# Forming the last batch's head matrix one stage earlier on the matmul queue of a fused conv, text and attention kernel

## The chip, the cores and the metric

One core of a Trainium2 chip runs the whole program. The metric is the device time of one execution in microseconds (us); lower is better. The kernel before took 3228.45 us (median of three runs, 3218.06 to 3231.32).

A core has five engines that run side by side and wait for each other through semaphores: PE multiplies matrices (and transposes, as a multiplication with the identity), DVE (vector) and ACT (scalar) work on tiles element by element, POOL (GpSimd) does the rest, and SP issues DMAs. Each engine executes its own list in order. PE writes only to PSUM (`PS`, eight banks); DVE and ACT read it there.

## The reference, cut to what matters

A gated convolution over 16 images (3136 tokens each) and a six-layer text encoder (77 tokens each) give `h`, 16 batches of 3213 tokens of 64 channels. Then comes a linear attention, and after it a mixture of experts. The change lies in the attention:

```python
b, n, c = x.shape
xn = rmsnorm(x, g_pre)
q, k, v = jnp.split(xn @ w_qkv, 3, axis=-1)      # 4 heads of 32
# mem_kv: 4 more keys and values, put ahead of k and v
q = softmax(q, axis=-2) * SCALE
k = softmax(k, axis=-1)
context = einsum('bhdn,bhen->bhde', k, v)
out = einsum('bhde,bhdn->bhen', context, q)
out = rmsnorm(out @ w_out + b_out, g_out)
return out + x
# h = h + attention(layernorm(h)), then the experts on layernorm(h)
```

The kernel does not form `out` per head. It normalises the 128x128 context of a batch, masks it to its four diagonal blocks (`CN`), transposes it (`CT`) and multiplies it with `w_out`: the head matrix `MM`, 128x73, which with the queries gives `out @ w_out` at once (and the router's numbers in nine more columns).

## The kernel before

Three stages follow one another: convolution and text (to about 1395 us), attention (to about 2440 us), experts. The change is in the second alone.

**Turns.** The attention is a software pipeline, written out by hand in `batch()` of each engine. One turn `b` does three things at once: it prepares batch b+1 (`pre`: mean, centring, normalising, transposing X, and the bound for the keys), projects batch b to q, k and v and sums its context (`grp`), and finishes batch b-1 (`post1`: head matrix, outputs, residual, statistics) and b-2 (`post2`: routing to experts, slots). Turns -1 to 17 exist; those with `post1`, where the change acts, are turns 1 to 16. Turns 2 to 13 are the body of a loop of two turns, so at the start of every even turn from 4 PE jumps back. Turn 15 has no `pre`, turn 16 neither `pre` nor `grp`.

**Groups.** In a turn the 27 chunks of 119 tokens go in seven groups g = 0 to 6. Group 0's projections are already made at the end of the turn before (`project_first`, `project_keys`). What stands at g = 0:

- DVE: `XG` (L1430), `rden`, `CN` (L1433) from the finished context; `queries` of group 0 (L1395 to L1410: maximum, sum of the exponentials, difference, reciprocal, and `QN`); then the sum over X of the next batch (`FS<-X`, L1463), its scaling (L1464), the copy `CT` of the transposed context (L1467), the centring `XC` (L1474), and `MM` (L1478), for which DVE waits until PE has multiplied.
- PE: transposes `CN` (L843), projects group 1 (24 matmul rows `WQ,XNT`), multiplies the memory keys and values (`VM,EMT`) and sums the context of group 0 (`V,EK`), multiplies `CT` with `w_out` (`wout_s,CT`), and transposes the last `QN` of the batch before (L811). Then comes group 2.
- ACT: when group 1 is projected, `V` and `EK`, then the exponential `QE` of group 0, seven squares of rows of batch b-2 (`SQ<-ROW,ms`), the copy `QT`, and at g = 1 the square of the centred X (`SQ<-XC`).

At g = 1 DVE does `queries` of group 1, in which `qsum` (L1399) waits for `QE` of group 0; then `vv3` (L1470), which waits for the last of ACT's squares of rows, and the sum over the square of XC (L1481), which waits for `SQ<-XC`. Its result goes through a chain of small steps to `rr`, by which XN (L1452) and so the transposes for the next batch are made. POOL scatters the rows of batch b-2 by index and raises `vv3` to a power (L1177).

All matmuls go through one helper (L539), all of ACT's operations through another (L936), so their rows are told apart by their tiles.

Of the kernel before, what the change touches and what calls it, by code (L numbers as in the profile page):

```python
# [26 lines left out]
P = 128  # L27
# [41 lines left out]
CX = C + E + 1  # L69
# [7 lines left out]
def early_fusion(nc, x_pad, x_txt, pos_ids, tw1, tb1, tw2, tb2, tw3, tb3, emb, iw, pw, ln1w, ln1b, ln2w, ln2b,  # L77
# [9 lines left out]
    with ExitStack() as ctx:  # L87
# [6 lines left out]
        PS = ctx.enter_context(nc.psum_tensor("PS", [P, 8, 512], F32))  # L94
# [23 lines left out]
        wout_s = sb("wout_s", [P, CX])  # L118
# [413 lines left out]
        def _(pe):  # L532
# [5 lines left out]
            def mm(o, w, r, start=True, stop=True):  # L538
                return nc.tensor.matmul(o, w, r, start=start, stop=stop)  # L539
# [298 lines left out]
            def batch(b, par, grp=True, pre=True, post1=True, post2=True):  # L838

                for g in range(NG):  # L840
                    if post1 and g == 0:
                        wait_first(z["p_cn"], b)
                        nc.tensor.transpose(PS[:, TA, 0:P], CN[:, :], ident[:, :]).then_inc(z["p_ct"], 1)  # L843
                    if grp and g + 1 < NG:
                        project(b, par, g + 1)
                    if post2 and g == 3:
                        pe.wait_ge(z["p_rt"], b - 1)
                        mm(PS[0:CP, TB, 0:E], TRI[:, :], RT[:, :], start=True, stop=False)
                        mm(PS[0:CP, TB, 0:E], ONES[0:CP, :], CR[:, :], start=False, stop=True).then_inc(z["p_tri"], 1)
                    if pre and 2 <= g < 6:  # L850
                        if grp:
                            pe.wait_ge(z["q_trc"], NG * b + g - 1)
                        wait_first(z["f_xn"], b + 2)
                        turn_x(g - 2)
                    if post1 and 1 <= g < 3:
                        outputs(b, par, 2 * g - 2)
                    if pre and 4 <= g < 6:
                        if g == 4 and post2:
                            pe.wait_ge(z["p_slot"], b - 1)
                        if g == 4 and post1:  # L860
                            pe.wait_ge(z["p_yb"], 4 * b)
                        keys(b + 1, 1 - par, 2 * g - 8)
                    if pre and g == 6:
                        project_first(b + 1, 1 - par)

                    if grp and g == 0:
                        pe.wait_ge(z["f_emc"], b + 1)
                        mm(PS[:, CTX, 0:HID + 1], EMT[par][:, :], VM[:, :], start=True, stop=False)
                    if grp:
                        if g >= 3:  # L870
                            gate_x(par, g)
                        context(b, par, g)
                    if post1 and g == 0:
                        pe.wait_ge(z["p_ctc"], b)
                        mm(PS[:, TA, 0:CX], CT[:, :], wout_s[:, :]).then_inc(z["p_m"], 1)
                    if pre and 2 <= g < 6:
                        pe.wait_ge(z["f_trc"], TURNS * (b + 1) + g - 1)
                    for bq, pq, gq in lagged(b, par, g, 1, grp, post1):
                        turn_q(bq, pq, gq)
                    if pre and g == 6:  # L880
                        pe.wait_ge(z["f_nk"], b + 2)
                        mm(PS[0:2, TA, 0:P], NKP[:, :], ident[:, :]).then_inc(z["f_nkr"], 1)
                    if post1 and 1 <= g < 3:
                        outputs(b, par, 2 * g - 1)
                    if pre and 4 <= g < 6:
                        keys(b + 1, 1 - par, 2 * g - 7)
                    if pre and g == 6:
                        pe.wait_ge(z["f_wrow"], b + 2)
                        project_keys(b + 1, 1 - par)
                        wait_first(z["f_em"], b + 2)  # L890
                        nc.tensor.transpose(PS[0:MEM, TB, 0:P], EM[:, :], ident[:, :]).then_inc(z["f_emt"], 1)
# [307 lines left out]
        def _(dve):  # L1199
# [218 lines left out]
            def batch(b, par, grp=True, pre=True, post1=True, post2=True, h=0):  # L1418
# [6 lines left out]
                for g in range(NG):  # L1425
# [30 lines left out]
                    if pre and g == 2:  # L1456
                        cp.after(ve.reciprocal(FX[1 - par][:, :], rr[:, CH:2 * CH]))
                        dve.wait_ge(z["f_xs"], b + 2)
                        ve.tensor_tensor(FX[1 - par][:, :], FX[1 - par][:, :], XS_[1 - par][:, 0, :], ALU.mult
                                         ).then_inc(z["f_fy"], 1)  # L1460
                    if pre and g == 0:
                        dve.wait_ge(x_in[1 - par], 16 * (h + par + 1))
                        cp.after(ve.reduce_sum(fs[:, :], X[1 - par][:, :, :], AX))  # L1463
                        cp.after(ve.tensor_scalar(fs[:, :], fs[:, :], -1.0 / C, None, ALU.mult))  # L1464
                    if post1 and g == 0:
                        dve.wait_ge(z["p_ct"], b)
                        ve.tensor_copy(CT[:, :], PS[:, TA, 0:P]).then_inc(z["p_ctc"], 1)  # L1467
                    if post2 and g == 1:
                        dve.wait_ge(z["p_v2s"], b - 1)
                        ve.tensor_scalar(vv3[:, :], vv3[:, :], 1.0 / C, LN_EPS, ALU.mult, ALU.add  # L1470
# [249 lines left out]
```

## Time and profile before

| | |
|---|---|
| median of three runs | 3228.45 us (3218.06 to 3231.32) |
| profiled execution, its own time | 3220.7 us |
| its span, first to last instruction | 3218.8 us |
| busy over the span: PE, DVE, ACT, POOL | 83%, 67%, 55%, 42% |
| one turn in the middle of the stage | 61.6 us |
| mean granted clock of PE over the span | 0.866 |

The profile covers one execution. Besides the totals it has the start and length of every instruction, how long its engine was idle before it, and who ended that idle time ("<-"). A row `[4.50 <-PE PS L539]` reads: the engine stood idle 4.50 us, until PE wrote PS at L539. "issue" is idle time for which the profile names no releaser; it can be a wait that is executed as an instruction of its own. `PEclk` is the granted share of PE's clock: 1.00 is 2.4 GHz, 0.50 is 1.2 GHz. "x" is the number of instructions merged into a row.

### The profile page before, as it was taken

How to read it: one execution, taken by the hardware profiler on the slowest of the kernel's cores; microseconds unless marked ns; L12 is line 12 of the kernel's file. 1: busy time of each engine (PE TensorE's matmuls, PEld its weight loads, DVE VectorE, ACT ScalarE, POOL GpSimd, SP SyncE). 2: the span in 40 equal slices, each digit the busy share in tenths (PEclk: the TensorE clock that was granted, in tenths of full speed). 3: DMA queues.
4: the chain of work that ended last, by engine and by line, in shares of the span. 5: the costliest groups of instructions: out<-in, count | busy, mean ns of one | idle time of the engine just before them, and what ended most of it. 6: DMA issues, size and time to landing. Idle time of an engine off the chain costs nothing.

```text
span 3218.8 us, 60678 instructions
## 1 busy us (share of the span) xinstructions
PE 2658.4 (83%) x18391; PEld 1726.0 (54%) x18391; DVE 2162.8 (67%) x4880; ACT 1758.5 (55%) x4217; POOL 1344.3 (42%) x1191
## 2 busy tenths in 40 slices
PE   5998989989989989859888888888860778887875
PEld 3655656656656656537676676676650333333332
DVE  4665656656656566547888888878851677777775
ACT  2544444445444444426666667667651776776674
POOL 1001001010010010000377767777778577777777
PEclk9998989989989899868778778778765898999897
DMA  2222212212222222110111211211111111111110
GB/s 71 74 75 59 74 56 76 78 52 75 74 59 74 67 65 76 54 36 19 41 36 46 47 32 34 46 29 28 37 16 22 33 43 42 52 37 35 52 29 16
DMA packets 199832, 158.10 MB, mean 49 GB/s; under 512 B 104627, under 2 KB 178042, under 8 KB 199691
## 3 DMA queue, kind: packets, MB, share of 16 engines
q1 hardware_dynamic: 162379, 139.66, 15.8%
q0 software_dynamic: 37312, 16.67, 2.8%
q8 instruction: 75, 1.23, 0.2%
q14 instruction: 66, 0.54, 0.1%
HBM read 95.74 MB, written 74.37 MB: 53 GB/s over the span
## 4 chain that ended last, share of the span: by engine, by line
issue 38%; PE 27%; POOL 20%; DVE 9%; DMA 4%; ACT 1%; POOLq 1%; DVEq 0%; SPq 0%; ACTq 0%
PE PS L539 24%; POOL slots_scratch L1162 14%; POOL out L1192 4%; DMA out<-OE,IDX 4%; PE PS L608 2%; POOL strs L1143 1%; DVE QT L1626 1%; DVE QT L1623 1%; DVE QT L1620 1%; DVE QT L1625 1%; DVE QT L1616 1%; DVE OE L1627 1%; PE PS L589 1%; DVE QT L1622 1%; POOL rr L1177 1%
## 5 line engine op out<-in xcount | busy, mean ns | idle before, releaser
L1192 POOL DMA_INDIRECT out<-OE,IDX x512 | 537.8, 1050 | 175.5 <-issue 138.1
L1162 POOL DMA_INDIRECT slots_scratch<-ROW,SLOT x432 | 543.7, 1259 | 129.6 <-issue 129.6
L936 ACT ACTIVATE S<-PS,b2c 128x448 f32<-128x448 f32 (+1 forms) x560 | 314.3, 630 | 152.6 <-PE PS L539 152.6
L1152 POOL COPY XB<-XNt 77x64 f32 x96 | 50.7, 528 | 739.7 <-PE PS L539 715.0
L539 PE MATMUL PS<-WQ,XNT 64*119 64x128 f32 x2592 | 311.0, 347 | 19.7 <-issue 0.4
L539 PE MATMUL PS<-H,w2c 64*128 64x224 f32 (+1 forms) x2240 | 310.1, 403 | 13.1 <-ACT S L936 13.1
L539 PEld LDWEIGHTS PS<-WQ,XNT 64*119 64x119 f32 x2592 | 230.8, 221 | 109.3 <-PE PS L539 72.2
L1243 DVE SCALAR_TENSOR_TENSOR TS<-S,PA 128x448 f32<-128x448 f32 x448 | 264.9, 614 | 21.5 <-ACT S L936 18.5
L539 PE MATMUL PS<-HE,W2E 128*64 128x504 f32 x512 | 275.8, 666 | 0.4 <-ACT HE L936 0.4
L539 PE MATMUL PS<-TS,w3c 128*64 128x224 f32 (+1 forms) x2240 | 256.1, 362 | 9.0 <-DVE TS L1243 9.0
L1143 POOL TENSOR_TENSOR strs<-st,halfneg 77x16 f32<-77x16 f32 x13 | 39.7, 3053 | 499.7 <-DVE st L1219 499.7
L1323 DVE TENSOR_TENSOR KX<-XT,hmask 64x616 f32<-64x616 f32 x96 | 76.1, 793 | 251.8 <-ACT XT L936 248.8
L539 PEld LDWEIGHTS PS<-H,w2c 64*128 64x128 f32 (+1 forms) x2240 | 196.7, 192 | 77.2 <-issue 55.0
L919 PE MATMUL PS<-ident,RX 126*128 126x126 f32 x512 | 85.1, 292 | 181.5 <-DVE RX L1602 181.3
L539 PE MATMUL PS<-PA,w1c 128*64 128x224 f32 (+1 forms) x1792 | 220.2, 366 | 5.5 <-DVE XS L1352 3.5
L936 ACT ACTIVATE RX<-R 126x64 f32<-126x64 f32 x516 | 184.8, 431 | 72.8 <-DMA R<-slots_scratch 71.6
L539 PEld LDWEIGHTS PS<-TS,w3c 128*64 128x64 f32 (+1 forms) x2240 | 139.5, 135 | 117.9 <-issue 88.7
L936 ACT ACTIVATE HE<-PS,B1E 128x504 f32<-128x504 f32 x256 | 160.4, 677 | 33.2 <-PE PS L539 28.7
L936 ACT ACTIVATE H<-PS,b1c 128x224 f32<-128x224 f32 x112 | 50.0, 447 | 231.3 <-PE PS L539 230.6
L936 ACT ACTIVATE SQ<-ROW,ms 119x64 f32<-119x64 f32 x432 | 143.5, 335 | 54.8 <-DVE ms L1572 54.8
L539 PEld LDWEIGHTS PS<-PA,w1c 128*64 128x64 f32 (+1 forms) x1792 | 108.6, 135 | 112.3 <-issue 88.7
L1170 POOL TENSOR_TENSOR rr<-vv,halfneg 119x27 f32<-119x27 f32 x16 | 74.7, 4671 | 216.4 <-DVE vv L1549 216.3
(226 smaller groups left out, 5781.2 us busy)
## 6 DMA issues: line engine op xcount, KB each, us to landing
PA<-in_x_pad SPq DMA_DIRECT2D x224, 145.0 KB, 2.9
PB<-in_x_pad SPq DMA_DIRECT2D x224, 116.0 KB, 2.7
R<-slots_scratch SPq DMA_DIRECT2D x129, 133.9 KB
slots_scratch<-zeros SPq DMA_DIRECT2D x96, 178.5 KB, 2.7
X<-h_scratch SPq DMA_DIRECT2D x16, 803.2 KB
out<-ROW SPq DMA_DIRECT2D x16, 803.2 KB
h_scratch<-OT SPq DMA_DIRECT2D x112, 112.0 KB, 1.9
out<-OE,IDX POOLq DMA_INDIRECT x512
```

Source lines behind the costliest of these rows:

```text
L539: return nc.tensor.matmul(o, w, r, start=start, stop=stop)
L589: last = nc.tensor.transpose(PS[0:TP, 5, 256 + P * r:256 + P * r + P], MT[:, r::2], ident[:, :])
L608: last = nc.tensor.transpose(PS[0:SEQ, 6 + s, o:o + SEQ], PR[:, s, o:o + SEQ], ident[0:SEQ, 0:SEQ])
L919: last = nc.tensor.transpose(PS[:, q % 2, SP_ * k4:SP_ * k4 + SP_], RX[q % 2][:, k4, :, :].rearrange("p a c -> p (a c)"), ident[0:SP_, 0:SP_])
L936: return nc.scalar.activation(o, i, f, **kw)
L1143: gp.tensor_tensor(strs[:, :], st2[:, :], halfneg[0:SEQ, 0:NB], ALU.pow).then_inc(z["ln_pow"], 1)
L1152: gp.tensor_copy(XB[q][:, :], XNt[:, bass.ds(k * 4 + q, 1), :].rearrange("p o c -> p (o c)"))
L1162: gp.indirect_dma_start(out=slots_d[:, :], out_offset=bass.IndirectOffsetOnAxis(ap=SLOT[par][:, j:j + 1], axis=0), in_=ROW[par][:, j, :], ...
L1170: gp.tensor_tensor(rr2[:, :], vv2[:, :], halfneg[0:CP, 0:CH], ALU.pow).then_inc(z["p_pow"], 1)
L1192: gp.indirect_dma_start(out=out_rows, out_offset=bass.IndirectOffsetOnAxis(ap=IDX[q][:, k4:k4 + 1], axis=0), in_=OE[q][:, k4, :], in_offse ...
L1243: ve.scalar_tensor_tensor(TS[0:m, c, :].rearrange("p (r w) -> p r w", w=HW), S[0:m, c, :].rearrange("p (r w) -> p r w", w=HW), 1.0, views( ...
L1323: ve.tensor_tensor(KX[:, :, :], bc(XT[:, :].unsqueeze(1), [C, HEADS, SEQ]), bc(hmask[:, :].unsqueeze(2), [C, HEADS, SEQ]), ALU.mult).then_ ...
```

## The change

Two blocks are put elsewhere; nothing is added or dropped. PE's product of `CT` and `w_out` (waiting for the copy, `p_ctc`) is put directly behind the projections of group 1, ahead of the memory product and the context of group 0. DVE's copy `CT` (waiting for PE's transpose, `p_ct`) is put ahead of the sum over X and its scaling.

```diff
@@ PE, batch() @@
                     if grp and g + 1 < NG:
                         project(b, par, g + 1)
+                    if post1 and g == 0:
+                        pe.wait_ge(z["p_ctc"], b)
+                        mm(PS[:, TA, 0:CX], CT[:, :], wout_s[:, :]).then_inc(z["p_m"], 1)
                     if post2 and g == 3:
...
                         context(b, par, g)
-                    if post1 and g == 0:
-                        pe.wait_ge(z["p_ctc"], b)
-                        mm(PS[:, TA, 0:CX], CT[:, :], wout_s[:, :]).then_inc(z["p_m"], 1)
                     if pre and 2 <= g < 6:
@@ DVE, batch() @@
+                    if post1 and g == 0:
+                        dve.wait_ge(z["p_ct"], b)
+                        ve.tensor_copy(CT[:, :], PS[:, TA, 0:P]).then_inc(z["p_ctc"], 1)
                     if pre and g == 0:
                         dve.wait_ge(x_in[1 - par], 16 * (h + par + 1))
                         cp.after(ve.reduce_sum(fs[:, :], X[1 - par][:, :, :], AX))
                         cp.after(ve.tensor_scalar(fs[:, :], fs[:, :], -1.0 / C, None, ALU.mult))
-                    if post1 and g == 0:
-                        dve.wait_ge(z["p_ct"], b)
-                        ve.tensor_copy(CT[:, :], PS[:, TA, 0:P]).then_inc(z["p_ctc"], 1)
```

On PE, at g = 0 of a turn in the loop (`WQ,XNT` is the projection of group 1, `V,EK` the context of group 0, `wout_s,CT` the moved product, `ident,QN` the transposes of the last group of the batch before):

```order
 L539 MATMUL PS<-NKR,ONER 119x512
 L539 MATMUL PS<-WQ,XNT 119x128 x12
+L539 MATMUL PS<-wout_s,CT 128x73
 L539 MATMUL PS<-VM,EMT 128x129
 L539 MATMUL PS<-V,EK 128x129 x4
-L539 MATMUL PS<-wout_s,CT 128x73
 L811 MATMUL PS<-ident,QN 128x119 x3
 L539 MATMUL PS<-NKR,ONER 119x512
```

The product has moved past the memory product and the four context products; what follows behind them is as it was.

On DVE, at g = 0 of turn 1 (the later turns differ only by instructions of the loop's counters; the lines of the changed kernel are three higher for the sum and four lower for the copy):

```order
 L1406 RECIPROCAL rq<-qsum 119x12
 L1410 TENSOR_TENSOR QN<-QE,rq 119x384
-L1463 TENSOR_REDUCE FS<-X 119x27
-L1464 TENSOR_SCALAR FS<-FS 119x27
-L1467 COPY CT<-PS 128x128
+L1463 COPY CT<-PS 128x128
+L1466 TENSOR_REDUCE FS<-X 119x27
+L1467 TENSOR_SCALAR FS<-FS 119x27
 L1474 TENSOR_TENSOR XC<-X,FS 119x1728
 L1478 TENSOR_TENSOR MM<-PS,bout_s 128x73
```

The copy stands first and the sum and its scaling behind it; `XC` and `MM` keep their places. The order on ACT, POOL and SP is the same in both kernels.

## Rows read from the trace of the kernel before

**Rows 1.** The page: busy time, share of the span, instructions.

```profile
PE 2658.4 (83%) x18391; PEld 1726.0 (54%) x18391; DVE 2162.8 (67%) x4880; ACT 1758.5 (55%) x4217; POOL 1344.3 (42%) x1191
```

**Rows 2.** Waits of DVE, 1478 to 2380 us: total, times, longest.

```profile
DVE MM L1478 <- PE PS L539: 74.7, 15, 8.0
DVE CR L1531 <- PE PS L539: 3.5, 6, 0.7
```

**Rows 3.** Groups of instructions by line: busy us, mean ns | idle before.

```profile
L539 PE MATMUL PS<-wout_s,CT 128*128 128x73 f32 x32 | 8.8, 380 | 1.1 <-DVE CT L1467 1.1
```

**Rows 4.** Timeline of DVE, turn 6: start us, length us, [idle before].

```profile
1782.74 0.56 DVE L1410 TENSOR_TENSOR QN<-QE,rq 119x384 f32<-119x384 f32 x1
1783.22 1.95 DVE L1463 TENSOR_REDUCE FS<-X 119x27 f32<-119x1728 f32 x1
1785.19 0.18 DVE L1464 TENSOR_SCALAR FS<-FS 119x27 f32<-119x27 f32 x1
1785.84 0.29 DVE L1467 COPY CT<-PS 128x128 f32<-128x128 f32 x1 [0.46 <-PE PS L843]
1786.04 1.95 DVE L1474 TENSOR_TENSOR XC<-X,FS 119x1728 f32<-119x1728 f32 x1
1793.50 0.23 DVE L1478 TENSOR_TENSOR MM<-PS,bout_s 128x73 f32<-128x73 f32 x1 [5.51 <-PE PS L539]
...
1794.25 0.68 DVE L1399 TENSOR_REDUCE qsum<-QE 119x16 f32<-119x512 f32 x1
...
1796.50 1.94 DVE L1481 TENSOR_REDUCE vv<-SQ 119x27 f32<-119x1728 f32 x1
```

**Rows 5.** Timeline of PE, turn 6.

```profile
1785.28 0.45 PE L843 MATMUL PS<-ident,CN 128*128 128x128 f32 x1 [2.47 <-issue]
...
1790.31 0.79 PE L539 MATMUL PS<-VM,EMT 4*128 4x129 f32 x2
...
1792.92 0.54 PE L539 MATMUL PS<-wout_s,CT 128*128 128x73 f32 x2
```

**Rows 6.** Timeline of ACT, turn 6.

```profile
1790.43 0.60 ACT L936 ACTIVATE V<-PS 119x512 f32<-119x512 f32 x1 [3.81 <-PE PS L539]
...
1791.40 0.63 ACT L936 ACTIVATE QE<-QS 119x512 f32<-119x512 f32 x1
...
1793.91 0.34 ACT L936 ACTIVATE SQ<-ROW,ms 119x64 f32<-119x64 f32 x1
...
1794.59 1.64 ACT L936 ACTIVATE SQ<-XC 119x1728 f32<-119x1728 f32 x1
```

**Rows 7.** Timeline of DVE and of ACT, turn 5, the same place.

```profile
1730.53 0.23 DVE L1478 TENSOR_TENSOR MM<-PS,bout_s 128x73 f32<-128x73 f32 x1 [4.50 <-PE PS L539]
...
1733.52 1.95 DVE L1481 TENSOR_REDUCE vv<-SQ 119x27 f32<-119x1728 f32 x1
...
1731.61 1.64 ACT L936 ACTIVATE SQ<-XC 119x1728 f32<-119x1728 f32 x1
```

**Rows 8.** Timeline of DVE and PE later in turn 6.

```profile
1812.52 0.69 DVE L1399 TENSOR_REDUCE qsum<-QE 119x16 f32<-119x512 f32 x1 [0.62 <-ACT QE L936]
...
1815.56 0.17 DVE L1531 TENSOR_TENSOR CR<-CR,RT 119x8 f32<-119x8 f32 x1 [0.58 <-PE PS L539]
...
1839.33 1.03 PE L811 MATMUL PS<-ident,QN 119*128 119x119 f32 x4 [4.48 <-issue]
```

**Rows 9.** Timeline of PE and DVE later in turn 5.

```profile
1758.86 0.60 PE L811 MATMUL PS<-ident,QN 119*128 119x119 f32 x4 [1.04 <-DVE QN L1410]
...
1768.54 1.15 DVE L1416 TENSOR_REDUCE KM<-PS 128x1 f32<-128x952 f32 x1 [2.91 <-PE PS L539]
```

**Rows 10.** Busy us (x) of PE, PEld, DVE, ACT, POOL; PEclk; DMA: five low stretches.

```profile
1480.00:1500.30 20.30, 19.27 (x99) 15.82 (x99) 15.91 (x34) 7.80 (x14) 0.00 (x0) 0.50 0.00 1
...
1715.50:1732.40 16.90, 14.51 (x66) 10.34 (x66) 10.46 (x21) 11.63 (x51) 11.51 (x10) 0.50 0.29 62
1759.90:1773.30 13.40, 13.29 (x51) 8.73 (x53) 10.05 (x10) 4.15 (x12) 11.03 (x9) 0.50 0.29 77
1780.30:1804.00 23.70, 20.80 (x104) 17.01 (x104) 16.94 (x38) 12.31 (x42) 13.90 (x9) 0.50 0.14 29
2323.10:2343.30 20.20, 15.50 (x72) 11.08 (x74) 9.77 (x28) 12.79 (x62) 12.04 (x11) 0.50 0.24 47
```

**Rows 11.** Timeline of DVE, turn 15.

```profile
2348.67 0.69 DVE L1399 TENSOR_REDUCE qsum<-QE 119x16 f32<-119x512 f32 x1 [4.23 <-ACT QE L936]
```

## The prediction
> **What bounds the kernel now.** I read the page first [rows 1]: PE is busiest, DVE next, and no engine is full, so the chain has to be followed from engine to engine inside the stage. Then the waits of DVE over the turns [rows 2]: 74.7 us in 15 waits stand before `MM`, about 5 us a turn. It is the longest wait of DVE and the one that the change aims at. Then the timelines of one even turn (turn 6, from 1779.9 us) and one odd turn (turn 5, from 1718.3), engine by engine, asking at each wait whether the next engine in the chain was held up by it.
>
> The chain over two turns is this. PE starts turn 6 after its loop's jump, at 1785.28 [rows 5], and from there has no gap above 0.25 us until it waits 4.48 us for DVE's last `QN`, before 1839.33 [rows 8]. DVE in turn 6 is brought back to PE's time twice after `MM`: it waits 0.62 us for `QE` at 1812.52, which ACT can make only behind PE's projections, and 0.58 us for PE at 1815.56 [rows 8]. Only from there to the end of the turn does DVE set the pace. In turn 5 DVE works without a gap from `MM` at 1730.53 [rows 7] until PE waits 1.04 us for it at 1758.86; then PE is late, and DVE waits 2.91 us at 1768.54 [rows 9]; from there DVE leads to the end.
>
> **The change on PE.** Nothing is added. The moved product is a pair of matmul rows, 32 rows of 0.38 us in all [rows 3], 0.54 us for the pair in turn 6 [rows 5]. It goes in at 1790.31, where `VM,EMT` stands now, in place of 1792.92. `VM,EMT` and the context of group 0 come about 0.4 us later (the pair's start to the next row's), and the transposes of `QN` behind them come when they came. ACT's copy `QT` needs those and is behind its squares of rows anyway. The copy `CT` is done at 1786.13 by the same times as now [rows 4], 4.2 us before PE wants it, so the new wait on PE costs nothing. If the copy came after 1790.3, every us would be a us of PE with projections of group 2 and the outputs queued behind it.
>
> **The change on DVE.** PE's transpose of `CN` starts at 1785.28 and `CT` 0.56 us later [rows 4, 5]; that is PE's time and stays. DVE is ready after `QN`, at about 1783.2, and now stands idle until 1785.84, where before it did the sum over X and then waited 0.46 us. The sum (1.97 us to its scaling) and the scaling (about 0.2) follow from 1786.04, so `XC` starts at 1788.2 in place of 1786.04 and ends at 1790.2. That is 2.2 us later and costs nothing: `MM` can't start before the product, at 1790.31 + 0.58 (the distance of product and `MM` now) = 1790.9, and ACT comes to the square of XC at 1794.59 [rows 6]. In turn 5 the wait for the transpose is short and `XC` is later by less.
>
> So `MM` starts at 1790.9 and not at 1793.50: 2.6 us off a wait of 5.51. What is late next? Directly behind `MM` stands the maximum of group 1 (0.60 us), then `qsum`, which waits for `QE`. ACT starts `V` when PE has projected group 1, at 1790.43, and `QE` ends at 1791.40 + 0.63 = 1792.03 [rows 6]. `qsum` therefore starts at 1792.06 in place of 1794.25: 2.2 us are left. From `qsum` to L1481, the sum over the square of XC, it is 2.25 us [rows 4], so DVE would be there at 1794.3. But L1481 waits for `SQ<-XC`, and ACT works without a gap from `V` through `QE`, seven squares of rows (the last at 1793.91) and `QT` to `SQ<-XC`, which ends at 1794.59 + 1.64 = 1796.23 [rows 6]. None of these five steps starts earlier by the change, since the first waits for PE's projections. L1481 starts at 1796.26 in place of 1796.50. **Of 2.6 us, 0.24 are left.** Turn 5 gives the same: `SQ<-XC` ends at 1731.61 + 1.64 = 1733.25, L1481 started at 1733.52 [rows 7]. The distance is 0.18 to 0.27 us in all of turns 1 to 14. What DVE did between was work that ended just in time; now it will wait about 0.4 us at `qsum` and 2 us at L1481. All that comes of group 1 (the `rr` chain, XN, the transposes of X) hangs on L1481. `vv3` does come 2 us sooner, with POOL's power behind it, but POOL is busy 42% [rows 1] and holds up nobody there.
>
> **The sum.** In the six even turns from 4 to 14 (six waits at L1531 in [rows 2], that of turn 6 in [rows 8]) the 0.24 us are lost in DVE's waits for PE. In the eight others of turns 1 to 14 they pass on: 8 x 0.24 = 1.9 us. In the odd turns PE comes 0.24 us sooner out of its wait at 1758.86, just ahead of the low stretch from 1759.9, and 0.24 us later into full clock at 1804 [rows 10] if those borders stay in time; at half clock that is 0.12 us won and 0.12 given back. Turn 15 has no square of XC, and there DVE waits 4.23 us for `QE` after its `MM` [rows 11], which eats the whole of it. In turn 16 nothing stands between the two places on PE. Total: 2 us less. The profiled execution took 3220.7 us, so it would take 3218.7; it lies 0.24% under the median, from which I count: 3228.45 - 2 = 3226 us.
>
> **Bounds.** The smallest cost of the moves is zero gain, 3228: a pair period held by PE alone. The largest is 2.2 us in each of the 14 turns, if nothing behind `qsum` bound (rival 1). I take the value near zero, since the rows that bind stand next to the moved ones.
>
> **Rivals.**
>
> *1. The whole earlier `MM` arrives (30 us faster).* 14 turns x 2.2 us = 30.8 us: 3198. The wait in [rows 2] speaks for it. Against it: L1481 behind ACT's chain, and the waits in [rows 8] for half the turns, which alone would halve it to 15 us. ACT's seven squares would have to be out of the way. The Trainium skill, Perfetto Trace Analysis, Optimization Strategy, says to find the gaps of the engine one optimises for and let what blocks them start sooner or end faster; followed for DVE's largest gap it gives this rival. The rows agree that the gap closes; they don't agree that the time follows. Chance 0.05.
>
> *2. PE's clock stays up in the odd turns (about 19 us faster).* At 1759.9 the granted clock goes from 1.00 to 0.50 (2.4 to 1.2 GHz) for 13.4 us [rows 10], right behind PE's 1.04 us wait [rows 9]. In that stretch PE is late for the key bound, and DVE waits 2.91 us. If the wait, shortened by 0.24 us, no longer brings the clock down, this goes, with the 0.24: 3.15 us in each of the six odd turns that have this fall (3 to 13), 19 us, 3209. For it: an idle time just before. Against it: 0.8 us of idle time stays, and the waits before the low stretches from 1715.5 and 1780.3 are not touched. It decides at the row that now reads 1.04. The Trainium skill, TensorE: Matmul & The Clock Gate, HAM oscillation, has it that idle gaps of PE let the clock drop and the next work starts cold; the rows here agree in kind (the low stretch follows the wait). Chance 0.09.
>
> *3. The clock comes back later (12 to 24 us slower).* The product leaves its place at 1792.92, and the context moves by 0.4 us within the low stretch from 1780.3 to 1804 [rows 10]. Low stretches after a turn's start are not all equal: 16.9 us in turn 5, 20.3 in turn 1, 20.2 in turn 15. So a difference of 3.4 us is seen with like work. If the changed mixture makes turns 2 to 14 rise as much later, PE loses 3.4 / 2 = 1.7 us in each turn in which it leads: seven even turns 12 us, all fourteen 24 us; 3240 to 3252. For it: unequal stretches. Against it: PE does the same rows, without a gap, in both orders. It decides from a low stretch of turn 6 that ends at 1807 and not at 1804. Chance 0.07.
>
> *4. The new order misses.* If `XC` ended after the product (0.7 us of cover in turn 6), `MM` would be later by the rest; with rows of 1.95 us that don't vary, this stays under 0.5 us a turn and is hidden by the same wait at L1481. It is within the forecast.
>
> **How the numbers follow.** Forecast 0.79, rival 1 0.05, rival 2 0.09, rival 3 0.07. About 0.5%, 16 us, is what a measurement of this kernel can tell from no change. Faster: rivals 1 and 2, 0.14. Slower: the upper half of rival 3 and a little unseen, 0.05. Same 0.81. The forecast's own range, with the spread of the runs before (3218 to 3231), is 3217 to 3232. To hold 8 in 10 with the cases beside it I take 3208 (rival 2) to 3238.
>
> **What would show it.** In the profile after: the wait before `MM` falls from 5.5 to about 0.7 us in turn 6 (1790.2 to 1790.9); new idle time before `CT` of about 2.5 us in even turns from turn 4; a new wait of about 0.4 us before `qsum` and of about 2 us before L1481, put down to ACT, fourteen times; the waits before L1531 a little longer; the turn at 61.4 us as now. I am wrong if L1481 starts more than 0.3 us earlier after the turn's first row (ACT's chain was not fixed), if the low stretch at 1760 is gone (rival 2), or if those at the turns' starts are longer (rival 3).

## The result and the profile after

The changed kernel took 3205.82 us (median of four runs, 3200.14 to 3207.09), the kernel before 3226.95 on the same chip (four runs, 3218.06 to 3231.32): ratio 0.9935, interval 0.991 to 0.9959. Repeated in twelve runs on another occasion (below) it was 3206.6 against 3216.79: 0.9973, 0.9959 to 0.9987. So it is faster, by 10 to 21 us, where I forecast 2. In the five later comparisons, on several chips, the median of the kernel before, over 22 to 29 runs each, was 3216 to 3222; so the four runs of the first may have lain high, and with them the 3228.45 from which I counted.

The page, answering to [rows 1]:

```profile
PE 2637.1 (82%) x18391; PEld 1705.8 (53%) x18391; DVE 2164.8 (68%) x4880; ACT 1760.6 (55%) x4217; POOL 1348.5 (42%) x1191
```

DVE and ACT work as long as before; PE is 21.3 us less busy with the same instructions. The same work at another clock, then: the median of the mean granted clock is 0.870 over the twelve runs of the changed kernel and 0.863 over the 23 of the kernel before beside them. The windows of turns 2 to 13 (start of `XG` in turn 2 to that in turn 14; columns as in [rows 10]), before and after:

```profile
1537.20:2271.20 734.00, 644.85 (x4489) 498.36 (x4489) 605.78 (x1248) 477.54 (x1499) 510.36 (x333) 0.78 0.17 38
```

```profile
1536.80:2256.20 719.40, 621.68 (x4488) 478.04 (x4488) 606.52 (x1248) 479.43 (x1500) 511.90 (x331) 0.80 0.17 39
```

14.6 of the 15.1 us between the two spans lie here, and the granted clock is higher. The waits of DVE over the same stretch as [rows 2], after:

```profile
DVE vv L1481 <- ACT SQ L936: 26.5, 14, 2.2
DVE MM L1478 <- PE PS L539: 24.9, 16, 5.5
...
DVE CT L1463 <- PE PS L843: 19.2, 14, 3.2
```

`MM` waits 24.9 us in place of 74.7, and two new waits take its place: `CT` for PE's transpose and, fourteen times, L1481 for ACT. Turn 6 (it now starts at 1774.81), DVE, answering to [rows 4]:

```profile
1781.46 0.29 DVE L1463 COPY CT<-PS 128x128 f32<-128x128 f32 x1 [3.25 <-PE PS L843]
1781.67 1.94 DVE L1466 TENSOR_REDUCE FS<-X 119x27 f32<-119x1728 f32 x1
1783.65 0.20 DVE L1467 TENSOR_SCALAR FS<-FS 119x27 f32<-119x27 f32 x1
1783.88 1.96 DVE L1474 TENSOR_TENSOR XC<-X,FS 119x1728 f32<-119x1728 f32 x1
1787.07 0.23 DVE L1478 TENSOR_TENSOR MM<-PS,bout_s 128x73 f32<-128x73 f32 x1 [1.24 <-PE PS L539]
...
1788.08 0.69 DVE L1399 TENSOR_REDUCE qsum<-QE 119x16 f32<-119x512 f32 x1 [0.18 <-ACT QE L936]
...
1792.44 1.95 DVE L1481 TENSOR_REDUCE vv<-SQ 119x27 f32<-119x1728 f32 x1 [1.87 <-ACT SQ L936]
```

PE and ACT there, answering to [rows 5] and [rows 6]:

```profile
1780.98 0.45 PE L843 MATMUL PS<-ident,CN 128*128 128x128 f32 x1 [2.90 <-issue]
...
1786.33 0.70 PE L539 MATMUL PS<-wout_s,CT 128*128 128x73 f32 x2
1786.96 0.80 PE L539 MATMUL PS<-VM,EMT 4*128 4x129 f32 x2
```

```profile
1786.45 0.60 ACT L936 ACTIVATE V<-PS 119x512 f32<-119x512 f32 x1 [4.57 <-PE PS L539]
...
1790.77 1.63 ACT L936 ACTIVATE SQ<-XC 119x1728 f32<-119x1728 f32 x1
```

This is the forecast's picture for DVE: the product stands ahead of `VM,EMT`, `MM` comes directly behind it, and `SQ<-XC` ends at 1792.40, where L1481 starts. In turn 5, answering to [rows 7]:

```profile
1726.02 0.24 DVE L1478 TENSOR_TENSOR MM<-PS,bout_s 128x73 f32<-128x73 f32 x1 [1.54 <-PE PS L539]
...
1731.38 1.95 DVE L1481 TENSOR_REDUCE vv<-SQ 119x27 f32<-119x1728 f32 x1 [1.87 <-ACT SQ L936]
```

`MM` is at 9.76 us after the turn's start (1716.26) where it was at 12.20, L1481 at 15.12 where it was at 15.19. The direct path gives as little as forecast: 2.4 us become 0.07.

Yet turn 5 takes 58.6 us and not 61.6, turn 6 60.7 and not 61.2. Later in turn 5, PE and the window that answers to the low stretch from 1759.9 in [rows 9, 10]:

```profile
1756.49 0.60 PE L811 MATMUL PS<-ident,QN 119*128 119x119 f32 x4 [0.55 <-DVE QN L1410]
```

```profile
1757.90:1771.30 13.40, 9.69 (x79) 6.91 (x75) 12.97 (x20) 6.43 (x25) 11.03 (x9) 0.93 0.33 85
```

PE waits 0.55 us and not 1.04, the clock is at 0.93 and not 0.50, PE starts 79 rows where it started 51, and DVE is busy 12.97 us of 13.4: its wait of 2.91 us for the key bound is gone. Of the six odd turns from 3 to 13, all 61.4 to 61.6 us long before, four now take 58.2 to 58.6. That is rival 2. The low stretch at the start of turn 6 has moved too: it is about as long as before (23.9 us, and 23.7 in [rows 10]), but it begins and ends sooner, so the full clock is back 18.4 us after the turn's start in place of 24.1:

```profile
1769.30:1793.20 23.90, 16.58 (x74) 11.73 (x74) 14.85 (x32) 14.35 (x62) 14.78 (x12) 0.50 0.26 53
```

Why the clock's pattern changed the forecast doesn't say. One place where the two kernels differ is here. POOL and DVE in turn 5 of the kernel **before**, around DVE's small steps on `gs`:

```profile
1752.27 1.09 POOL L1162 DMA_INDIRECT slots_scratch<-ROW,SLOT  x1 [0.30 <-issue]
```

```profile
1752.35 0.44 DVE L1537 TENSOR_REDUCE gs<-PX 119x27 f32<-119x216 f32 x1
1752.82 0.53 DVE L1538 TENSOR_SCALAR gs<-gs 119x27 f32<-119x27 f32 x1
1752.91 0.46 DVE L1539 TENSOR_SCALAR gs<-gs 119x27 f32<-119x27 f32 x1
1753.41 0.19 DVE L1542 TENSOR_TENSOR gs<-gs 119x27 f32<-119x27 f32 x1
```

And **after**:

```profile
1748.56 1.30 POOL L1162 DMA_INDIRECT slots_scratch<-ROW,SLOT  x1 [0.30 <-issue]
```

```profile
1750.25 0.46 DVE L1537 TENSOR_REDUCE gs<-PX 119x27 f32<-119x216 f32 x1
1750.74 0.18 DVE L1538 TENSOR_SCALAR gs<-gs 119x27 f32<-119x27 f32 x1
1750.83 0.17 DVE L1539 TENSOR_SCALAR gs<-gs 119x27 f32<-119x27 f32 x1
1751.04 0.19 DVE L1542 TENSOR_TENSOR gs<-gs 119x27 f32<-119x27 f32 x1
```

Before, the last scatter of the turn ends at 1752.27 + 1.09 = 1753.36, and the two operations, begun inside it, end at 1753.35 and 1753.37. They take 0.53 and 0.46 us, where the same two take 0.18 and 0.17 with POOL quiet: they are held up by the scatter. After, the scatter ends at 1749.86, before they start. The Trainium skill, SBUF — State Buffer, Who interferes with whom, has that VectorE in a two-port mode, which a tensor_scalar can enter, and GpSimd lock each other out for a whole instruction, while a reduction never takes part. The trace agrees in part. L1538, begun 0.55 us into the scatter, ends with it to 0.01 us. But the same operation and shape at L1464, begun 0.42 us into a scatter of 1.08 us (it started at 1723.24), takes its usual 0.18:

```profile
1723.66 0.18 DVE L1464 TENSOR_SCALAR FS<-FS 119x27 f32<-119x27 f32 x1
1763.47 0.68 DVE L1399 TENSOR_REDUCE qsum<-QE 119x16 f32<-119x512 f32 x1
```

So it isn't the whole of a scatter that blocks, as POOL's spans show it: the operations of this shape that are held up here began 0.55 us or later in one. L1537 is therefore no test for reductions, since it begins 0.08 us into the scatter. The second row is one: it begins 0.62 us into a scatter and keeps its usual 0.68, as the page has it.

POOL is sooner because `vv3` is. Its power in turn 5, before and after:

```profile
1733.70 4.67 POOL L1177 TENSOR_TENSOR rr<-vv,halfneg 119x27 f32<-119x27 f32 x1 [3.94 <-DVE vv L1470]
```

```profile
1729.60 4.67 POOL L1177 TENSOR_TENSOR rr<-vv,halfneg 119x27 f32<-119x27 f32 x1 [1.40 <-DVE vv L1470]
```

It comes 15.37 and 13.34 us after the turn's start, 2.03 us sooner, and behind it come ten scatters. The last of them ends at 35.03 and 33.60 us, only 1.43 us sooner: one scatter takes 2.50 us where the longest took 1.83. And the overlap isn't gone, it has moved. POOL and DVE 20 us into turn 5, **before**:

```profile
1738.61 1.14 POOL L1162 DMA_INDIRECT slots_scratch<-ROW,SLOT  x1 [0.23 <-issue]
1738.65 0.18 DVE L1498 TENSOR_SCALAR XS<-rr 119x27 f32<-119x27 f32 x1
1738.74 0.18 DVE L1499 TENSOR_TENSOR XS<-rr,FS 119x27 f32<-119x27 f32 x1
```

**After**:

```profile
1735.95 1.09 POOL L1162 DMA_INDIRECT slots_scratch<-ROW,SLOT  x1 [0.30 <-issue]
1736.62 0.43 DVE L1498 TENSOR_SCALAR XS<-rr 119x27 f32<-119x27 f32 x1
1736.70 0.34 DVE L1499 TENSOR_TENSOR XS<-rr,FS 119x27 f32<-119x27 f32 x1
1736.94 1.95 DVE L1452 TENSOR_TENSOR XN<-XC,rr 119x1728 f32<-119x1728 f32 x1
```

Now the two operations on `XS` end with a scatter, in every one of turns 2 to 13, odd and even, and XN (L1452) starts 20.68 us after the turn's start, where it was 20.64. So the 0.07 us of L1481 are spent there, and DVE's busy time as a whole doesn't fall. What is left in the odd turns is the place at `gs`: `MM`, `vv3`, power, scatters, `gs`, `SLOT` (35.00 and not 35.30 us after the start), `QN` of group 3.

### The profile page after: what moved, and what is told of

It reads as the page before. It is cut to its first block, busy times and chain, and to the rows that moved or that the text cites. A ratio compares the mean times of both kernels' runs of the same rounds, so it can differ in the third digit from the quotient of the medians.

```text
span 3203.7 us, 60664 instructions
## 1 busy us (share of the span) xinstructions
PE 2637.1 (82%) x18391; PEld 1705.8 (53%) x18391; DVE 2164.8 (68%) x4880; ACT 1760.6 (55%) x4217; POOL 1348.5 (42%) x1191
## 4 chain that ended last, share of the span: by engine, by line
issue 37%; PE 28%; POOL 20%; DVE 9%; DMA 4%; ACT 1%; POOLq 1%; DVEq 0%; SPq 0%; ACTq 0%
PE PS L539 25%; POOL slots_scratch L1162 14%; POOL out L1192 4%; DMA out<-OE,IDX 4%; PE PS L608 2%; POOL strs L1143 1%; DVE QT L1626 1%; DVE QT L1623 1%; DVE QT L1625 1%; DVE QT L1620 1%; DVE QT L1616 1%; PE PS L589 1%; DVE OE L1627 1%; DVE QT L1622 1%; POOL rr L1177 1%
## 5 line engine op out<-in xcount | busy, mean ns | idle before, releaser
L539 PE MATMUL PS<-H,w2c 64*128 64x224 f32 (+1 forms) x2240 | 310.8, 404 | 12.6 <-ACT S L936 12.5
L1170 POOL TENSOR_TENSOR rr<-vv,halfneg 119x27 f32<-119x27 f32 x16 | 74.7, 4670 | 226.8 <-DVE vv L1549 226.7
```

What stands on the lines that cost most here:

```text
L1170: gp.tensor_tensor(rr2[:, :], vv2[:, :], halfneg[0:CP, 0:CH], ALU.pow).then_inc(z["p_pow"], 1)
```

## The experiments

Theory A: PE's wait in mid odd turn is shorter by some tenths of a us, so the clock stays up (A2: the wait's length decides). Theory B: the place of the product among PE's rows lets the clock rise sooner. Theory P came last: it is POOL's scatters over `gs`. All ratios are to the kernel before, measured beside each. Its own runs spread from 3205 to 3235, so an effect under 0.2% needed twelve runs. Each trace is one execution, and not always a typical one.

**The parts.** The product on PE alone:

```diff
                         project(b, par, g + 1)
+                    if post1 and g == 0:
+                        pe.wait_ge(z["p_ctc"], b)
+                        mm(PS[:, TA, 0:CX], CT[:, :], wout_s[:, :]).then_inc(z["p_m"], 1)
```

> Only the product of CT and w_out is moved up on PE; DVE's copy CT stays behind the sum over X. In the trace of before, CT was ready at 1786.1 us in turn 6 and at 1724.2 in turn 5, and PE reaches the new place at 1790.3 and 1727.3, so the late copy costs nothing. Theory A (a lead of DVE of 0.24 us at the sum over the square of XC, passed on to PE's wait in the odd turns, keeps the clock up) and theory B (PE's clock rises earlier in the even turns because PE's rows stand in another order there) both expect the whole gain of the change: 3206 us against 3227, ratio 0.993 to 0.995. If the copy's place matters, less.

3202.36 us, ratio 0.9952 (0.9936 to 0.9968). The copy on DVE alone:

```diff
+                    if post1 and g == 0:
+                        dve.wait_ge(z["p_ct"], b)
+                        ve.tensor_copy(CT[:, :], PS[:, TA, 0:P]).then_inc(z["p_ctc"], 1)
                     if pre and g == 0:
```

> Only DVE's copy CT is moved ahead of the sum over X; PE's order is that of before. MM starts when it did. Theories A and B both expect no change, 3227 us, ratio 0.999 to 1.001, low stretches of the granted clock as before (one from 1760 us in turn 5). If the copy itself brought the gain, 3206.

3224.03, 1.0011 (0.9997 to 1.0025). The gain is the product's; the copy gives nothing. The product early in the turns of one parity alone (`and par == 0`, the even ones, then `and par == 1`, the odd ones):

> The product is moved up on PE in even turns alone (2, 4 to 16), DVE as in before. Theory A: the odd turns have no lead, PE's wait of 1.04 us there stays and the clock falls behind it, so 3225 us or more. Theory B: the low stretch at the start of the even turns ends at about 17.4 us into the turn in place of 24.6, and the time is that of the whole change, 3206 to 3212 us.

> The product is moved up on PE in odd turns alone (1, 3 to 15), DVE as in before. Theory A: L1481 has its lead of 0.24 us in the odd turns, so the time is that of the whole change, 3206 us. Theory B: the even turns keep their long low stretch, so 3225 us or more.

Even turns 0.9987 (0.9973 to 1.0002), odd turns 0.998 (0.9968 to 0.9993): neither is the whole, and only the odd turns' part is clear of the noise. Theory A expected the whole from the odd turns, theory B from the even ones; both missed.

**Is it DVE's lead?** One addition of the kernel before dropped (its output lacks the router's bias):

```diff
-                        ve.tensor_tensor(LG[:, :, :], LG[:, :, :], bc(gateb[:, :].unsqueeze(1), BE), ALU.add
-                                         ).then_inc(z["p_lg"], 1)
```

> The kernel before, PE's order untouched; DVE leaves out the addition of the router's bias (L1508, 0.41 us a turn, a result of its own that the output then lacks). DVE gets a lead of 0.4 us in each turn by other means than the change. Theory A (DVE's lead shortens PE's wait of 1.04 us in the middle of the odd turns, and with a wait that short the clock stays up) expects the low stretch at 1760 us gone from most odd turns, these at 58.5 us in place of 61.5, and about 0.5% less time: 3205 us against 3220. Theory B (the place of the product among PE's rows is what changes the clock) expects 3218 us, less than 3 us gained.

3220.05, 0.9999 (0.9981 to 1.0016): a lighter DVE brings nothing by itself. In its profile `gs` still takes 0.52 to 0.53 us in all six odd turns and PE waits 1.06 to 1.07; even so, two of them, 7 and 9, have no fall and take 58.5 us. The other way round, the product early with three small memsets on DVE behind L1481, or behind `SLOT`:

```diff
+                        for n in range(3):
+                            ve.memset(spare[:, 8 + n:9 + n], 0.0)
```

> The product moved up on PE, and three one-element fills put on DVE behind the sum over the square of XC (about 0.25 us), which take the lead away again. Theory A expects PE's wait in the middle of the odd turns back at about 1.04 us, the low stretch behind it back, and the time back at 3220 us. Theory B expects the gain kept: 3203 us.

> The product moved up on PE as in the change, and three one-element fills on DVE in group 3 behind the slots (about 0.25 us), which lie between the tile that lets PE go on (RT, L1526) and QN of group 3, for which PE waits in the middle of the turn. The wait goes from 0.8 back to about 1.04 us. Theory A2 expects low stretches in the middle of most odd turns and 3215 to 3222 us; theory B expects the gain kept, 3203 to 3208.

3208.06, 0.9951 (0.9933 to 0.9969), and 3206.28, 0.9935 (0.9916 to 0.9954): the gain stands. PE's waits in the odd turns are 0.8 us in both all the same (once 0.6), so the pads did not restore the 1.05 that A speaks of. They moved something else: DVE's idle time before `XG` of even turns, 0.3 us in the kernel before. From the profile of the second:

```profile
1783.50 0.38 DVE L1430 TENSOR_TENSOR XG<-PS,FX 119x216 f32<-119x216 f32 x1 [5.85 <-issue]
```

With the turns around it 64 and 55 us long, these two are poor tests of the clock. The wait filled with four small matmuls on PE, in the kernel before:

```diff
+                    if grp and g == 4:
+                        for _ in range(4):
+                            mm(PS[:, CTX, 480:512], ident[:, :], ident[:, 0:32], start=False, stop=False)
```

> The kernel before with four small matrix products (identity by 32 columns, into columns that nothing reads) put on PE in group 4 just ahead of the transposes for which PE waits 1.04 us. PE works in that wait and nothing gets a lead. If it is PE's idle time there that brings the clock down (theory A), the low stretch behind it goes and the time falls to 3205 us. If it is DVE's lead itself that counts, or the product's place (theory B), 3220 us or a little more (0.4 us of PE work in the even turns, which have no wait there).

3225.16, 1.0011 (0.9993 to 1.0028). Inconclusive as to the time: every even turn from 4 on got a second stall of PE, which eats what could have been won:

```profile
1795.59 0.45 PE L843 MATMUL PS<-ident,CN 128*128 128x128 f32 x1 [2.41 <-issue]
1798.61 0.75 PE L539 MATMUL PS<-NKR,ONER 128*119 128x512 f32 x1 [2.57 <-issue]
```

But with the wait filled none of the six odd turns has the fall in mid turn. Four of them take 58.7 to 58.9 us, with `gs` at 0.53. The other two take 61.1, because the low stretch at their start ends 23.0 us in, where it ended at 14.1 in turn 5 before. In its turn 5 (start 1728.8) the clock is up in mid turn all the same:

```profile
1769.00:1786.00 17.00, 14.10 (x111) 10.31 (x109) 15.66 (x23) 8.99 (x30) 14.63 (x9) 1.00 0.24 65
```

**Is it the place on PE?** The product early, but `MM` held on DVE until the context of group 0 is done; and the kernel before with one more product of the same size on PE at g = 0:

```diff
                         dve.wait_ge(z["p_m"], b)
+                        if grp:
+                            dve.wait_ge(z["q_ctx"], NG * b + 1)
```

```diff
+                    if grp and post1 and g == 0:
+                        mm(PS[:, CTX, 0:CX], BD[:, :], wout_s[:, :])
```

> The product moved up on PE as in the change, but DVE's MM waits besides for the end of group 0's context on PE, so that it starts when it did in the kernel before (about 12.1 us into an odd turn, 13.6 into an even one). DVE has no lead at all. Theory B (the place of the product among PE's rows in the low stretch lets the clock rise earlier) expects most of the gain kept: about 3208 us, 0.9945 to 0.997, with rises about 11 us after PE's restart and not 18. If the gain comes by way of DVE (MM, QS, QN and vv3 of group 1 earlier), 3220 us, ratio 0.999 to 1.001.

> The kernel before, with a second product of the same size (BD by w_out, into columns of PSUM that the context then overwrites) put on PE where the change has its product; the real one stays behind the context. It adds about 0.4 us of PE work a turn, at most 3 us where PE leads. Theory B, if what counts is a product of full height ahead of the memory product, expects rises as in the change and 3208 to 3213 us. If it counts that the product is gone from behind the context, or if the gain comes by way of DVE, 3220 to 3225 us.

3236.76, 1.007 (1.0043 to 1.0098), and 3232.28, 1.0045 (1.0021 to 1.0068). With the product in its early place and `MM` at 12.5 us in odd turns, nothing is left of the gain. That speaks against B alone; but this kernel too has the large DVE stall moved (even turns of 55 to 59 us beside odd ones of 66 to 68 up to turn 11), so the size says little. In both, `gs` is long again in most turns.

**What `MM`'s free time can buy.** The wait at L1481 is ACT's order. In the changed kernel ACT squares XC ahead of the seven squares of rows, and DVE does `vv3` behind L1481:

```diff
+                    if pre and g == 0:
+                        act.wait_ge(z["f_xc"], b + 2)
+                        fn(SQ[:, :, :], XC[:, :, :], ACT.Square).then_inc(z["f_sq"], 1)
```

> The whole change, and on ACT the square of XC ahead of the seven squares of rows (with vv3 on DVE behind the sum over the square of XC), so that the 2.2 us which the earlier MM gives reach the chain to XN. If ACT's order is what ate the lead, DVE's wait of 1.87 us at that sum goes, PE's wait in the middle of the turn with it, and the time is below that of the whole change: 3195 us or less against 3203 to 3206. If PE's rows bound there anyway, 3203.

3200.05, 0.9927 (0.9901 to 0.9953). The same kernel and the changed one again, side by side with twelve runs for the latter:

> The change itself, once more, on the same chip as the others of this comparison: 3203 to 3208 us, ratio 0.9935 to 0.996. Its trace is a second sample of where the clock rises in its turns.

> The change with the square of XC ahead of the seven squares of rows on ACT, once more beside the change: DVE's chain is 1.9 us shorter in each of 13 turns, but PE then leads in most, and the gain of the first run was about 6 us beyond the change. Expected 3200 us, 3 to 8 us below e15. If the first run's gain was the chip's, no difference.

The change 3206.6, 0.9973 (0.9959 to 0.9987); with the square first 3192.07, 0.9929 (0.9906 to 0.9952). That is the fastest version. ACT's order alone, with the late product, was not run. L1481 in its turn 5, which started at 1717.2:

```profile
1730.13 1.95 DVE L1481 TENSOR_REDUCE vv<-SQ 119x27 f32<-119x1728 f32 x1
```

12.9 us after the start in place of 15.1, without a wait; turns 2 to 13 take 699.7 us, and PE's mid-turn wait is gone. `gs` is long again (0.51 to 0.52) in three of the six odd turns, and these three are among the shortest, 56.7 to 56.9 us. The sum over SQ2 (L1547) put behind the queries and the maximum of group 4, in the kernel before, in the changed one, and with the square first:

```diff
-                    if post1 and g == 3:
+                    if pre and g == 4:
+                        max_keys(b + 1, 0)
+                    if post1 and g == 4:
                         dve.wait_ge(z["p_yb"], 4 * b)
```

> The kernel before, the product and the copy where they were. On DVE the sum over the squares of Y (L1547 and L1549, 2.1 us) is moved from ahead of the queries of group 4 to behind them and the first key maximum. QN of group 3 comes 2 us earlier, so PE's wait of 1.04 us in the middle of the turn goes, without any instruction added; DVE's work up to the turn's end is the same. Theory A2 (this idle time of PE, by its length, decides whether the clock falls in the odd turns; the change acted by making it 0.8 us) expects the low stretch in the middle of the odd turns gone, these at 58.5 us in place of 61.5, and 3205 us against 3222. Theory B (the product's place itself) expects 3220.

> The whole change, and the sum over the squares of Y behind the queries of group 4 on DVE. Theory A2 expects what is left of low stretches in the middle of turns to go: 3200 us or a little less, and the runs close together. Theory B expects 3205, as the change alone.

> The whole change, the square of XC ahead of the seven squares of rows on ACT, and the sum over the squares of Y behind the queries of group 4 on DVE. If both waits (DVE's at L1481, PE's in the middle of the turn) cost what they seem to, this is the fastest version: 3190 us or less. If DVE's work up to the turn's end binds, no more than the square moved alone: 3200.

1.0002 (0.9983 to 1.002), 0.9986 (0.9966 to 1.0005), 0.9988 (0.9969 to 1.0007). A miss: no gain clear of the noise in any of the three, where 3190 to 3205 us were expected. In the profiles PE's mid-turn wait for `QN` is gone and most odd turns take 58 to 59 us, but the stretch from turn 16 to the experts is 2.9 us longer and turn 15 up to 5.5. This doesn't explain the medians: the profiled execution of the first took 3207.03, the shortest of its twelve, whose median is 3223.11. What the three do show, with the filled wait and the two profiles of the square first, is that the wait matters: in the 36 odd turns from 3 to 13 of these six profiles, none with a wait over 0.3 us there, a single low stretch begins in mid turn (6.8 us, turn 13 of the first).

**POOL alone.** DVE, PE and ACT in the order of the kernel before; one number on POOL, so that 18 of the 27 scatters go ahead of the power and 9 behind it. Then the changed kernel with 16 and 11:

```diff
-            MOST = 17
+            MOST = 18
```

> The kernel before with one number changed on POOL: of a turn's 27 scatters 18 and not 17 go out in the first group, ahead of the power of vv3, and 9 and not 10 behind it. PE, DVE and ACT have the rows and the order of the kernel before; the product stays late. In the odd turns of the kernel before DVE's two small operations on gs (L1538 and L1539) take 0.53 and 0.46 us and not 0.18 and 0.17, and end as the last scatter of POOL ends (turn 5: 34.49 + 0.53 = 35.02 us after the turn's start, scatter 33.94 + 1.09 = 35.03). With the product early that scatter ends at 33.6, because MM, vv3 and POOL's power come 2 us sooner, and the operations are short. Theory P: this wait for POOL is what the earlier product takes away: DVE comes 0.3 us sooner to QN of group 3, PE waits 0.8 and not 1.05 us, and the clock does not fall in mid odd turn. Expected by P: last scatter ends at 33.6, gs 0.18/0.17, PE's wait near 0.8, odd turns of 58.5 us in most; median 8 to 20 us under the kernel before, ratio 0.994 to 0.998. Rival B, the place of the product among PE's rows: the gs operations get short all the same, the clock keeps its pattern, turns stay at 61.5, ratio 0.999 to 1.001.

> The changed kernel with one number changed on POOL: 16 scatters in the first group and 11 behind the power of vv3. The last scatter of an odd turn then ends one scatter (1.39 us) later, at 33.6 + 1.39 = 35.0 us after the turn's start, as in the kernel before, and lies over the operations on gs at 34.5. PE, DVE and ACT keep the order of the changed kernel. Theory P: gs takes 0.53/0.46 us again in the odd turns, PE's wait in mid odd turn is 1.05 us again, the clock falls behind it, and most of the gain is gone: ratio to the kernel before 0.998 to 1.001. Rival B (the product's place): gs gets longer but the gain stays: ratio 0.993 to 0.997. In between if both carry a part.

Scatter sooner: 3207.43, 0.9973 (0.9952 to 0.9993). Scatter later: 3210.1, 0.9988 (0.9966 to 1.0011). One number on POOL thus gives the kernel before a gain as large as the change gave in its twelve runs, with the late product, and with `MM` waiting 4.5 us as ever. In its profile `XS` keeps its 0.18 us, but the edit moves the scatters in every turn and not at `gs` alone: in four even turns `FS` (L1464) is now lengthened, to 0.45 us. Its turn 5 (start 1723.9), and the window from 41.6 us after the start:

```profile
1758.35 0.18 DVE L1538 TENSOR_SCALAR gs<-gs 119x27 f32<-119x27 f32 x1
```

```profile
1764.09 0.60 PE L811 MATMUL PS<-ident,QN 119*128 119x119 f32 x4 [0.79 <-DVE QN L1410]
```

```profile
1765.50:1778.90 13.40, 9.69 (x79) 6.91 (x75) 12.97 (x20) 6.42 (x25) 11.03 (x9) 1.00 0.34 85
1779.20:1799.70 20.50, 16.19 (x74) 11.56 (x74) 12.12 (x25) 12.48 (x51) 12.56 (x12) 0.50 0.27 56
```

The wait is 0.79 and the clock stays at 1.00. The low stretch at the next turn's start is 20.5 us where it was 23.7 [rows 10], and turn 6 has neither of the waits of 0.62 and 0.58 us of [rows 8]: 58.5 + 59.9 = 118.4 us for the pair, before 61.6 + 61.2 = 122.8.

The scatter put back over `gs` in the changed kernel, turn 7 (start 1837.6):

```profile
1871.43 1.08 POOL L1162 DMA_INDIRECT slots_scratch<-ROW,SLOT  x1 [0.30 <-issue]
```

```profile
1871.99 0.52 DVE L1538 TENSOR_SCALAR gs<-gs 119x27 f32<-119x27 f32 x1
```

```profile
1878.02 0.60 PE L811 MATMUL PS<-ident,QN 119*128 119x119 f32 x4 [1.07 <-DVE QN L1410]
```

```profile
1879.20:1892.60 13.40, 9.92 (x79) 6.98 (x77) 12.97 (x19) 6.65 (x26) 11.03 (x9) 1.00 0.29 78
```

`gs` is long and PE waits 1.07 us, as before the change, and still the clock stays up. So A2 is false: the wait's length alone doesn't decide, though a wait stands before the falls. The profiled runs, odd turns 3 to 13 (lengths from one `XG` to the next):

| kernel | product | `gs` L1538 | PE's wait for `QN` | odd turns under 59 us |
|---|---|---|---|---|
| before | late | 0.53 | 1.04 to 1.07 | 0 of 6 |
| lighter DVE | late | 0.52 to 0.53 | 1.06 to 1.07 | 2 of 6 |
| scatter sooner | late | 0.18 | 0.75 to 0.81 | 5 of 6 |
| scatter later | early | 0.52 | 0.80 to 1.07 | 4 of 6 |
| change, first and again | early | 0.18 | 0.38 to 0.80 | 4 and 5 of 6 |
| product alone | early | 0.18 | 0.56 to 0.80 | 6 of 6 |

With the scatter sooner the pattern of the kernel before breaks up. With the product early it breaks up too, even with the overlap put back, and with a lighter DVE in part, with neither. One profiled execution stands for each row. The intervals of the last two experiments overlap, and that of the scatter later (0.9966 to 1.0011) holds both no gain and the whole gain of the change. That POOL's scatters can move the clock's pattern is shown, by one trace and by the times; how much of the change's own gain comes through them is open.

## Why the prediction was wrong

**The steps that held.** The product on PE with no wait of PE for `CT` but one of 1.4 us; `MM` 2.4 us earlier in turn 5 (2.6 forecast for turn 6); the new waits at `CT` (2.5 forecast, 3.25 measured in turn 6), `qsum` (0.4, 0.18) and L1481 (2 us fourteen times, 1.87 and fourteen times). The wait before `MM` in turn 6 was forecast at 0.7 and is 1.24. "**Of 2.6 us, 0.24 are left**" was rather too much: 0.07 in turn 5, and nothing by XN. Rival 1 is out. One reading in the sum was wrong without weight: the six waits at L1531 in [rows 2] lie in the five even turns from 4 to 12 and in turn 15, not in turn 14, so nine turns and not eight pass the 0.24 us on, 2.2 us and not 1.9. With ACT's order changed as well the kernel is another 14.5 us faster (3206.6 to 3192.07), which fits a lead that ACT's order had eaten.

**The step that failed** is the clock's term in the sum. The 0.24 us were let through to PE "if those borders stay in time", and the low stretches were thus priced at 0.12 us won and 0.12 given back. The borders don't stay. In four of the six odd turns the fall in mid turn is gone, which gives 2.9 to 3.4 us each; the odd turns 3 to 13 together are 11.9 us shorter. The even turns from 4 to 12 are shorter by 0.6 to 1.7 us in four cases, and one is 1.8 longer. Turns 2 to 13 together give the 14.6 us, where the whole sum had 1.9. Rival 3 had the sign wrong: in the even turns from 4 to 12 the clock comes back 15.3 to 18.4 us after the start, before 24.1 to 24.5.

**What moved the borders** is known in part. One clause of the prediction put it at nothing: "`vv3` does come 2 us sooner, with POOL's power behind it, but POOL is busy 42% [rows 1] and holds up nobody there." I looked at who waits for POOL's results. DVE doesn't wait for a result at L1538, so no row of waits names POOL: the time sits in the operation's own length, 0.53 us for an operation of 0.18. The experiment with the scatter sooner refutes the clause: POOL's scatters placed otherwise are worth a ratio of 0.9973 by themselves.

**The second error was rival 2's chance, 0.09.** Its mechanism and price were right: 3.15 us for each odd turn with the fall, measured 2.9 to 3.4 in four of six. Its condition was mis-sized: the shortening of PE's wait was put at 0.24 from L1481 and is 0.27 to 0.65. Of that, 0.10 (turn 3) to 0.33 are a `QN` that comes sooner, over `gs`; the rest is PE that comes later to the wait. And the argument against it, "0.8 us of idle time stays", is refuted: in turn 11 the wait is 0.79 and the clock stays up, though in turn 9 it is 0.79 too and the clock falls. A turn that takes the same time to 0.4 us eleven times running had looked to me like a stable one; it was one that hung on a few tenths of a us. The time lay 2 us below the range's end, which rival 2 had set.

**Not settled.** What else makes the clock fall in mid turn. In all profiles each fall that begins 40 to 43 us into an odd turn has a wait of PE of 0.79 to 1.08 us just before it, and without the wait there is none but the short one named above. But it is not the length of the wait alone (1.07 us and no fall, 0.79 us with and without one), not the overlap at `gs` alone (no fall beside it in four odd turns of the scatter later), and not DVE's weight alone (the lighter DVE, no gain). The measured gain differs between 0.9935 and 0.9973 for the same kernel, with intervals that just touch; of the difference I have no cause but the four runs of the kernel before that may have lain high.

## What to carry to other kernels

Ask of each step that is moved not only who waits for its result, but which other engine's instructions it will then lie beside, and look for operations of one shape with two durations in the trace: a wait can hide inside a length. Then look where that wait has gone after the edit: here from `gs` to `XS`. Here the granted clock fell in the same place of every odd turn, and edits that shift DVE or POOL by tenths of a us won 3 us in some of these turns; such a case deserves a quarter or more of the chance, not a tenth. And a wait that is emptied without a gain shows where the next order has to change: here ACT's.

## What the runs showed of the hardware

- A TENSOR_SCALAR of 119x27 on DVE begun 0.55 us into an indirect scatter of POOL of 1.09 us ends with it (0.53 for 0.18 us); begun 0.42 us into one it keeps its 0.18. A TENSOR_TENSOR of that size begun 0.75 us into one takes 0.34, begun 0.13 us into one 0.18. A reduction begun 0.62 us into one keeps its 0.68.
- A few added instructions can move or make a stall of several us elsewhere in a loop: three memsets turned DVE's 0.3 us before `XG` in even turns into 5.85, four matmuls gave PE a second stall of 2.57 us in even turns. What these stalls are the profile doesn't name ("issue"); an edit meant as a small dose is then none.
- The same kernel before took 3205 to 3235 us in different executions, at a mean granted clock from 0.850 to 0.871.
